# An adaLN block on one core: attention one slot earlier, norms on ScalarE, the residual on VectorE, x1 through DRAM

## The chip, the core and the metric

One core of a Trainium2 chip runs the whole program. The metric is the device time of one execution in microseconds (us); the median of several executions counts. TensorE (PE) multiplies, VectorE (DVE) does elementwise work and row statistics, ScalarE (ACT) evaluates functions and copies, GpSimd (POOL) does elementwise work in SBUF, SyncE (SP) issues the DMAs.

## What is computed

Sixteen batches of a 512 x 512 tile go through one adaLN block. Cut to what matters:

```python
h = layernorm(x) * (1 + ca) + sa
z = layernorm(h, gamma, beta)
Q, K, V = split(z @ W_in + b_in)              # K and V then get a rotary turn
A = 0.5 * sum_s(K/|K| * V/|V|) + 0.5
x = x + ga * ((A * Q) @ W_out + b_out + h)    # this is x1
h = layernorm(x) * (1 + cb) + sb              # this is h2
x = x + gb * (fwht(silu(h @ W1.T) * (h @ W3.T)) @ W2.T)
```

D is 512, the hidden width H is 2048. Each product of matrices is made as three f16 products (high x high, high x low, low x high), so every operand is split into a high and a low half.

## The kernel before

A batch is four tiles of 128 rows (t = 0 to 3). The hidden width is 16 slices of 128 (j = 0 to 15), and the program is built of **slots**, one for each j. In slot j, TensorE does the feed-forward part of batch i and, mixed in, pieces of the attention of batch i+1:

- `up(i, j)`: 24 matmuls of 512 columns into `gate_ps` (first 12) and `lin_ps` (last 12);
- the pieces of `PIECE_A[j]`; then `down(i, j-1)`, 12 matmuls into the four accumulators `acc`; then the pieces of `PIECE_B[j]`.

A piece is 4 transposes (`z1T`, `h2T`, one per row tile) or 12 matmuls (`V`, `K`, `Q`, `O`) into one of two PSUM banks. `BANK0` and `BANK1` list in which order the pieces use their bank; a piece waits until the one before it in its bank was read (`bank_free`). A use of column sums, `A`, is strewn into `down` of slot 9.

The engines follow the same slots, each in program order:

- **ScalarE** `hidden`: silu of `gate_ps` into `hid` (L1012), later the f16 high half of `hid` (L1014). In `attend`: high halves and squares.
- **VectorE** `hidden`: `hid` times `lin_ps` (L883), which frees `lin_ps`. Then `attend(j)`, the attention steps of the slot: statistics of x and h in slots 1 to 3 (`x_stats`, `modulate`), the normalized rows `norm_h` (L727) and the low half of the transposed rows `z1_lo` (L731, frees the bank of `z1T`) in slots 2 to 7, then in slots 5 to 8 `take` V, `take` K (L740) and `products`, which ends with an eleven-step rsqrt on two columns. Slots 9 to 11 scale the Q tiles (L786), 11 to 13 add the attention to x (`residual`), 12 to 15 normalize x1 (L811), scale it (L820, four strips of 128 columns a tile) and copy the result to `h2t` (L878). `finish` at the end of slot 15 adds the feed-forward result into `xb`, tile by tile.
- **GpSimd** `hidden_lo`: low half of `hid` (L1121), which `down` waits for. Also the residual's first three passes over each tile (L1083 to L1085), the cross products of the rotary turn, the low half of h2 (L1100), and in the prologue the steps of W2's Hadamard transform (L247).
- **SyncE** waits in slot 0 for `move` (a VectorE copy of x1 from `xa` to `xb`), loads the next x into `xa` and the modulation rows, and stores `xb`.

Batch 0's attention runs alone in the **prologue**, together with the splitting of the weights. `Fori(0, 15)` is the loop over i; the last batch's feed-forward part stands behind it.

Of the kernel before, what the change touches and what calls it, by code (L numbers as in the profile page):

```python
# [33 lines left out]
P = 128  # L34
# [26 lines left out]
PIECE_A = {4: ["z1T0"], 5: ["z1T1", "V0"], 6: ["z1T2", "V1"], 7: ["z1T3", "V2"], 8: ["V3"], 9: ["Q0"],  # L61
           10: ["Q2"], 11: ["Q3"], 12: ["O1"], 13: ["O3"], 14: ["h2T1"], 15: ["h2T3"]}
PIECE_B = {5: ["K0"], 6: ["K1"], 7: ["K2"], 8: ["K3"], 10: ["Q1"], 11: ["O0"], 12: ["O2"],
           13: ["h2T0"], 14: ["h2T2"]}

A_SLOT = 9
# [13 lines left out]
CHAIN = LN_STEPS + 2 * (2 + LN_STEPS + 1) + T * (5 + RSQRT_STEPS) + 3 + T + 2 * LN_STEPS + 1  # L80

POOL_CHAIN = T * (2 + 3)


def adaln_block(nc, X, W_in, b_in, W_out, b_out, gamma, beta, W1, W2, W3, cond, wmod,
                ident_dram, hadamard_dram, cos_dram, sin_dram, out):
    mod_rows = nc.dram_tensor("mod_rows", [B, 4, D], F32, kind="Internal").ap()

    with ExitStack() as ctx:
# [34 lines left out]
        ss = sb("ss", [P, 2])  # L124
# [8 lines left out]
        gscale = sb("gscale", [P, C])  # L133
        gcol, bcol = sb("gcol", [P, C]), sb("bcol", [P, C])
# [44 lines left out]
        x_in, mod_in, gb_in, stored = map(sem, ("x_in", "mod_in", "gb_in", "stored"))  # L179
# [17 lines left out]
        gated, final, moved, h2_ready = map(sem, ("gated", "final", "moved", "h2_ready"))  # L197
        z1_ready, z1_hi, resid = map(sem, ("z1_ready", "z1_hi", "resid"))
        squares, cross, prod_ready = map(sem, ("squares", "cross", "prod_ready"))
# [10 lines left out]
        def freed(eng, name, b):  # L210

            k = 0 if name in BANK0 else 1
            uses = (BANK0, BANK1)[k]
            eng.wait_ge(bank_free[k], b * len(uses) + uses.index(name) + 1)

# [44 lines left out]
        def _(sp):  # L260
# [45 lines left out]
            def step(i, more):  # L306
                if more:
                    sp.wait_ge(moved, i + 1)
                    sp.dma_start(xa[:], x_view[i + 1]).then_inc(x_in, 16)
                    load_mods(sp, i + 1)  # L310
                for t in range(T):
                    sp.wait_ge(final, i * T + t + 1)
                    sp.dma_start(out_view[i, t], xb[:, t]).then_inc(stored, 16)
                if more:
                    load_gb(sp, i + 1)

            with sp.Fori(0, B - 1) as i:
                step(i, True)
            step(B - 1, False)
# [4 lines left out]
        def _(pe):  # L324
# [87 lines left out]
            def up(i, j):  # L412
                if j == 0:
                    pe.wait_ge(h2_ready, i + 1)
                for w, ps, read, filled in ((0, gate_ps, silu_done, gate_done), (1, lin_ps, hid_done, lin_done)):
                    if j:
# [4 lines left out]
            def down(i, j, a_of=None):  # L421
# [3 lines left out]
                for t in range(T):  # L425
                    w = [w2t[:, :, h, j, :] for h in range(2)]
# [6 lines left out]
                    if a_of is not None:  # L433
                        a_sums(a_of, t)

            def a_sums(b, c):

                if c == 0:
                    pe.wait_ge(bank_free[0], b * len(BANK0) + BANK0.index("A"))
                    pe.wait_ge(prod_ready, (b + 1) * T)  # L440
                ins = pe.matmul(bank_of("A")[:, c:c + 1], prod[:, 0, c], ones_col[:], start=True, stop=True)
                if c == C - 1:
                    ins.then_inc(bank_full[0], 1)

            def piece(name, b):
# [6 lines left out]
                if name.startswith("z1T"):  # L452
# [12 lines left out]
                elif name[0] == "Q":  # L465
                    freed(pe, "z1T3", b)
# [8 lines left out]
            def slot(j, i, b):  # L475
# [5 lines left out]
                a_of = b if j == A_SLOT else None  # L481
                if i is not None and j:
                    down(i, j - 1, a_of)
                elif a_of is not None:
                    for c in range(C):
                        a_sums(b, c)
# [3 lines left out]
                if i is not None and j == J - 1:  # L490
                    down(i, j)
# [14 lines left out]
            pe.wait_ge(w2_lo, C * C)  # L506
            with pe.Fori(0, B - 1) as i:
                for j in range(J):
                    slot(j, i, i + 1)
            for j in range(J):  # L510
                slot(j, B - 1, None)


        @block.vector
        def _(dve):
            k_chain = [0]
            counts = {}
# [7 lines left out]
            def link(b, ins):  # L525
# [3 lines left out]
                dve.wait_ge(chain, b * CHAIN + k_chain[0])  # L529
# [59 lines left out]
            def prep_win():  # L589

                for c in range(C):
# [6 lines left out]
                    if c == 1:  # L598
                        dve.wait_ge(q_norms, 1)
                        done(dve.tensor_reduce(col(N_Q), acc[3][:], AX.X, ALU.max), q_bound)  # L600
                dve.wait_ge(wout_hi, C)
# [41 lines left out]
            def prep_w2(m):  # L643

                if m == 0:
# [3 lines left out]
                    done(dve.tensor_reduce(bound[:, 7:8], ab[:], AX.X, ALU.max), w2_bounds)  # L649
# [7 lines left out]

                    done(dve.scalar_tensor_tensor(col(QB2), col(N_Q), float(D), bound_all[:, 2:3], ALU.mult, ALU.add))
# [541 lines left out]
```

## Time and profile before

| what | us |
|---|---|
| median of three runs | 3047.06 (3042.19 to 3049.12) |
| the profiled execution | 3037.81 |
| its span | 3035.8 |
| PE busy in it | 2830.8 (93%) |
| DVE busy | 1821.8 (60%) |
| POOL busy | 879.1 (29%) |
| ACT busy | 630.8 (21%) |

The granted TensorE clock is 0.981 of full speed over the span. A busy PE is no measure of idle room by itself: matmuls overlap, each is drawn about 0.38 us long, and they start closer together than that. So the rows on which the prediction rests are starts, waits and the time of single instructions in one pass of the loop.

### The profile page before, as it was taken

How to read it: one execution, taken by the hardware profiler on the slowest of the kernel's cores; microseconds unless marked ns; L12 is line 12 of the kernel's file. 1: busy time of each engine (PE TensorE's matmuls, PEld its weight loads, DVE VectorE, ACT ScalarE, POOL GpSimd, SP SyncE). 2: the span in 40 equal slices, each digit the busy share in tenths (PEclk: the TensorE clock that was granted, in tenths of full speed). 3: DMA queues.
4: the chain of work that ended last, by engine and by line, in shares of the span. 5: the costliest groups of instructions: out<-in, count | busy, mean ns of one | idle time of the engine just before them, and what ended most of it. 6: DMA issues, size and time to landing. Idle time of an engine off the chain costs nothing.

```text
span 3035.8 us, 40185 instructions
## 1 busy us (share of the span) xinstructions
PE 2830.8 (93%) x13268; PEld 1324.5 (44%) x13268; DVE 1821.8 (60%) x4474; ACT 630.8 (21%) x1142; POOL 879.1 (29%) x822
## 2 busy tenths in 40 slices
PE   6458999999999999999999999999999999999999
PEld 2233444444444444444444444444444444444444
DVE  5977657465655747565574756557474655747431
ACT  5322212111121211112121111212111221211111
POOL 1553314132231413233141313224131331414111
PEclk9678999999999999999999999999999999999999
DMA  7100010010101001010100101010010101001000
GB/s 269 70 15 25 1 43 1 1 43 1 43 1 43 1 1 43 1 43 1 43 1 1 43 1 43 1 43 1 1 43 1 43 1 43 1 3 40 1 18 14
DMA packets 39631, 78.14 MB, mean 26 GB/s; under 512 B 4368, under 2 KB 5648, under 8 KB 38880
## 3 DMA queue, kind: packets, MB, share of 16 engines
q1 hardware_dynamic: 39392, 75.02, 7.0%
q8 instruction: 141, 2.31, 0.3%
q14 instruction: 98, 0.80, 0.1%
HBM read 58.10 MB, written 16.91 MB: 25 GB/s over the span
## 4 chain that ended last, share of the span: by engine, by line
PE 49%; DVE 20%; issue 13%; POOL 5%; DMA 4%; ACT 2%; DVEq 0%; SPq 0%; POOLq 0%; ACTq 0%
PE bank L407 5%; PE bank L408 5%; PE bank L409 5%; PE gate_ps L407 4%; PE gate_ps L408 4%; PE gate_ps L409 4%; PE lin_ps L409 4%; PE lin_ps L407 4%; PE lin_ps L408 4%; PE acc L428 3%; PE acc L429 3%; PE acc L430 3%; DMA xa<-in_L_attn_X 3%; DVE hid L883 2%; DVE rs_t L687 2%
## 5 line engine op out<-in xcount | busy, mean ns | idle before, releaser
L1121 POOL TENSOR_TENSOR hl<-hid,hl 128x512 f16<-128x512 f32 x256 | 316.5, 1236 | 1591.0 <-ACT hl L1014 1591.0
L883 DVE SCALAR_TENSOR_TENSOR hid<-lin_ps,u,hid 128x512 f32<-128x512 f32 x256 | 191.6, 748 | 435.0 <-PE lin_ps L409 414.2
L407 PE MATMUL gate_ps<-h2t,w 128*128 128x512 f16 x1024 | 389.3, 380 | 18.4 <-issue 13.6
L407 PE MATMUL lin_ps<-h2t,w 128*128 128x512 f16 x1024 | 388.5, 379 | 10.3 <-DVE hid L883 10.0
L409 PE MATMUL gate_ps<-h2t,w 128*128 128x512 f16 x1024 | 389.4, 380 | 6.7 <-issue 6.7
L408 PE MATMUL gate_ps<-h2t,w 128*128 128x512 f16 x1024 | 389.2, 380 | 0.0
L428 PE MATMUL acc<-w2t,hl 128*128 128x512 f16 x1024 | 388.1, 379 | 0.2 <-POOL hl L1121 0.2
L409 PE MATMUL lin_ps<-h2t,w 128*128 128x512 f16 x1024 | 388.2, 379 | 0.0
L408 PE MATMUL lin_ps<-h2t,w 128*128 128x512 f16 x1024 | 388.2, 379 | 0.0
L430 PE MATMUL acc<-w2t,hl 128*128 128x512 f16 x1024 | 388.1, 379 | 0.0
L429 PE MATMUL acc<-w2t,hl 128*128 128x512 f16 x1024 | 388.1, 379 | 0.0
L1014 ACT ACTIVATE hl<-hid 128x512 f16<-128x512 f32 x256 | 161.2, 629 | 949.5 <-DVE hid L883 949.5
L1012 ACT ACTIVATE hid<-gate_ps,u 128x512 f32<-128x512 f32 x256 | 175.6, 686 | 723.9 <-PE gate_ps L409 657.7
L407 PE MATMUL bank<-win,z1t 128*128 128x512 f16 x512 | 196.9, 384 | 76.5 <-DVE z1t L731 76.5
L408 PE MATMUL bank<-win,z1t 128*128 128x512 f16 x512 | 196.3, 383 | 0.0
L409 PE MATMUL bank<-win,z1t 128*128 128x512 f16 x512 | 196.1, 383 | 0.0
L407 PEld LDWEIGHTS gate_ps<-h2t,w 128*128 128x128 f16 x1024 | 101.5, 99 | 139.9 <-issue 21.2
L407 PEld LDWEIGHTS lin_ps<-h2t,w 128*128 128x128 f16 x1024 | 100.2, 98 | 134.9 <-DVE hid L883 17.1
L740 DVE SCALAR_TENSOR_TENSOR kt<-bank,cols,bias_k 128x512 f32<-128x512 f32 x64 | 48.0, 751 | 184.5 <-PE bank L409 184.4
L409 PEld LDWEIGHTS gate_ps<-h2t,w 128*128 128x128 f16 x1024 | 100.3, 98 | 133.4 <-issue 14.7
L409 PEld LDWEIGHTS lin_ps<-h2t,w 128*128 128x128 f16 x1024 | 100.2, 98 | 120.9 <-issue 0.2
L430 PEld LDWEIGHTS acc<-w2t,hl 128*128 128x128 f16 x1024 | 100.1, 98 | 120.9
(217 smaller groups left out, 4154.1 us busy)
## 6 DMA issues: line engine op xcount, KB each, us to landing
xa<-in_L_attn_X SPq DMA_DIRECT2D x16, 1024.0 KB, 5.2
block_out<-xb SPq DMA_DIRECT2D x64, 256.0 KB, 2.5
w2t<-in_L_ffn_W SPq DMA_DIRECT2D x8, 1024.0 KB, 6.5
w<-in_L_wmod SPq DMA_DIRECT2D x6, 1024.0 KB, 13.3
ca<-mod_rows SPq DMA_DIRECT2D x16, 256.0 KB, 5.5
sa<-mod_rows SPq DMA_DIRECT2D x16, 256.0 KB, 5.7
ga<-mod_rows SPq DMA_DIRECT2D x16, 256.0 KB, 5.9
gb<-mod_rows SPq DMA_DIRECT2D x16, 256.0 KB, 4.0
```

What stands on the lines that cost most here:

```text
L407: pe.matmul(ps, lh, rh, start=k == 0, stop=False)
L408: pe.matmul(ps, lh, rl, start=False, stop=False)
L409: ins = pe.matmul(ps, ll, rh, start=False, stop=k == n - 1)
L428: pe.matmul(acc[t][:], a[0], w[0], start=j == 0, stop=False)
L429: pe.matmul(acc[t][:], a[0], w[1], start=False, stop=False)
L430: ins = pe.matmul(acc[t][:], a[1], w[0], start=False, stop=j == J - 1)
L687: link(b, dve.tensor_tensor(tv, yv, yv, ALU.mult))
L740: dve.scalar_tensor_tensor(dst[:], bank_of(f"{name}{t}")[:], col(U_IN), bias[:], ALU.mult, ALU.add)\
L883: dve.scalar_tensor_tensor(hid[:], lin_ps[:], u3[:, j:j + 1], hid[:], ALU.mult, ALU.mult).then_inc(hid_done, 1)
L1012: act.activation(hid[:], gate_ps[:], ACT.Silu, scale=u1[:, j:j + 1]).then_inc(silu_done, 1)
L1014: act.activation(hl[:, j % 2, 0], hid[:], ACT.Copy).then_inc(hi_done, 1)
L1121: pool.tensor_tensor(hl[:, j % 2, 1], hid[:], hl[:, j % 2, 0], ALU.subtract).then_inc(lo_done, 1)
```

## The change

All attention steps move to earlier slots, and some move to another engine:

- `z1T0`, `z1T1` stand in slot 2 and `z1T2`, `z1T3` in slot 3, two in each bank, behind `down`; V and K go to slots 4 to 7, the column sums become a piece `A0` of slot 8, and Q, O and h2T follow one slot earlier. Slot 15 has no piece any more.
- `norm_h`, `norm_x1` and the scaling of Q and of h2 become ScalarE activations (Identity with a scale and a bias column; VectorE makes the bias columns `nb_h`, `nb_x1`).
- The first three residual passes go from GpSimd to VectorE (`residual_start`), and the low half of h2 too (`h2_low`). `products` loses its rsqrt; this is `weigh`, which runs one slot later, behind V and the residual of that slot.
- `x_stats` reads the next x in slot 15, ahead of `hidden` (`attend_early`), and its remaining steps run in slot 0.
- x1 is written to DRAM tile by tile after `residual`, and read back into `xb`; `move` is gone. The next x is loaded once the last tile of x1 is normalized.
- `down(i, 15)` and `finish(i)` go to slot 0 of the next pass. The first slot stands ahead of the loop, which now runs slots 1 to 15 and then slot 0; one more batch stands behind it.
- In the prologue the scales of Q are made earlier.

The banks, and TensorE:

```diff
-BANK0 = ["z1T0", "z1T1", "K0", "z1T2", "K1", "z1T3", "K2", "K3", "A", "Q1", "O0", "O2", "h2T0", "h2T2"]
-BANK1 = ["V0", "V1", "V2", "V3", "Q0", "Q2", "Q3", "O1", "O3", "h2T1", "h2T3"]
+BANK0 = ["z1T0", "z1T2", "K0", "K1", "K2", "K3", "A0", "Q1", "Q3", "O1", "O3", "h2T1", "h2T3"]
+BANK1 = ["z1T1", "z1T3", "V0", "V1", "V2", "V3", "Q0", "Q2", "O0", "O2", "h2T0", "h2T2"]
...
             def down(i, j):
...
                 pe.wait_ge(lo_done, i * J + j + 1)
                 for t in range(T):
+                    if j == 0:
+                        pe.wait_ge(final, i * T + t + 1)
...
                 if i is not None and j:
-                    down(i, j - 1, a_of)
...
+                    down(i, j - 1)
+                elif i is not None and not first(i, j):
+                    down(i - 1, J - 1)
```

SyncE:

```diff
+                if b < B:
+                    for t in range(T):
+                        freed(sp, f"O{t}", b)
+                        sp.dma_start(x1_rows[b, :, t], xa[:, t]).then_inc(spilled, 16)
+                    if b + 1 < B:
+                        sp.wait_ge(z2_ready, (b + 1) * T)
+                        sp.wait_ge(spilled, 16 * T * (b + 1))
+                        load_x(b + 1)
```

VectorE, which runs `attend_early`, `hidden`, `finish` of the batch before in slot 0, and `attend`:

```diff
+                if j == 0:
+                    moments(b, T, 0, mv_x, r_x)
+                    centre(b, 0)
+                if j == 3:
+                    z1_lo(b, 0)
+                if j == 15 and not (isinstance(b, int) and b == last):
+                    x_stats(b, b + 1)
...
+                if j == 1:
+                    modulate(b, 0)
+                    centre(b, 2)
+                if j == 2:
+                    modulate(b, 2)
+                if j == 3:
+                    z1_lo(b, 1)
+                    residual_start(b, 0)
+                    z1_lo(b, 2)
+                    z1_lo(b, 3)
                 if 4 <= j < 4 + T:
...
+                    take(b, j - 4, "V", vt, bias_v)
+                    if j < 3 + T:
+                        residual_start(b, j - 3)
...
+                    if j > 4:
+                        weigh(b, j - 5)
+                    take(b, j - 4, "K", kt, bias_k)
+                    products(b, j - 4)
+                if j == 7:
+                    weigh(b, 3)
```

ScalarE, between the silu and the high half of `hid`:

```diff
+                if j == 2:
+                    norm_h(b, 0)
+                    norm_h(b, 1)
+                if j == 3:
+                    norm_h(b, 2)
+                    norm_h(b, 3)
+                if j == 12:
+                    norm_x1(b, 0)
+                    norm_x1(b, 1)
```

How the instructions stand, on TensorE around the third tile's transposes (`bank0<-ident,hbuf`). Before, in slot 6, they stand between `up` and V1 (`bank1<-win,z1t`), and K1 follows in their own bank 12 matmuls of `down` later:

```order
L409 MATMUL lin_ps<-h2t,w13 128x512
L450 REGISTER_ALU
L453 REGISTER_ALU
L455 MATMUL bank0<-ident,hbuf 128x128 x4
L450 REGISTER_ALU
L407 MATMUL bank1<-win,z1t 128x512
```

Now, at the end of slot 3, behind `down`:

```order
L452 MATMUL acc3<-w2t,hl 128x512
L461 REGISTER_ALU
L468 REGISTER_ALU
L470 MATMUL bank0<-ident,hbuf 128x128 x4
L461 REGISTER_ALU
L468 REGISTER_ALU
L470 MATMUL bank1<-ident,hbuf 128x128 x4
L437 REGISTER_ALU
L427 MATMUL gate_ps<-h2t,w13 128x512
```

The next thing on TensorE after both transposes is a whole `up`, which does not use their banks.

On VectorE before, from the end of slot 5 into slot 6 (`prod<-prod,wcol` is the last step of `products`):

```order
L762 TENSOR_SCALAR prod<-prod,wcol 128x512
L881 REGISTER_ALU
L883 SCALAR_TENSOR_TENSOR hid<-lin_ps,u,hid 128x512
L730 REGISTER_ALU
L731 TENSOR_TENSOR z1t<-bank,z1t 128x4x128
L208 REGISTER_ALU
L740 SCALAR_TENSOR_TENSOR vt<-bank,cols,bias_v 128x512
```

Now, in the same place of the attention (end of slot 5, slot 6):

```order
L780 TENSOR_TENSOR prod<-kv_tmp 128x128
L898 REGISTER_ALU
L900 SCALAR_TENSOR_TENSOR hid<-lin_ps,u,hid 128x512
L210 REGISTER_ALU
L765 REGISTER_ALU
L767 SCALAR_TENSOR_TENSOR vt<-bank,cols,bias_v 128x512
L752 TENSOR_TENSOR prod<-prod,bias_o 128x512
L546 REGISTER_ALU
L753 TENSOR_TENSOR prod<-prod,ga 128x512
L546 REGISTER_ALU
L754 TENSOR_TENSOR xa<-xa,prod 128x512
```

`hid` follows the products directly, no `z1t` step stands behind it, and the residual passes stand behind V.

On VectorE before, in slot 15 and at its end:

```order
L883 SCALAR_TENSOR_TENSOR hid<-lin_ps,u,hid 128x512
L208 REGISTER_ALU
L820 TENSOR_SCALAR kt<-bank,cbs 128x128 x4
L877 REGISTER_ALU
L878 COPY h2t<-prod 128x4096
L896 REGISTER_ALU
L899 REGISTER_ALU
L900 SCALAR_TENSOR_TENSOR acc<-acc,cols,gb 128x512
```

Now, in slot 15:

```order
L725 ISA
L727 BN_STATS stats<-xa 128x6 x4
L546 REGISTER_ALU
L898 REGISTER_ALU
L900 SCALAR_TENSOR_TENSOR hid<-lin_ps,u,hid 128x512
L894 ISA
L895 COPY h2t<-prod 128x4096
L716 COPY rs_t<-stats 128x1
```

The statistics of the next x (`stats<-xa`) have come in ahead of `hid`, `finish` has gone behind the next slot's `hid`.

## Rows read from the trace of the kernel before

**Rows 1.** Stages: us, busy us of each engine (instructions), PEclk, DMA share, GB/s
```profile
970.00:1147.00 177.00, 171.10 (x811) 79.31 (x808) 108.01 (x271) 33.61 (x60) 49.17 (x48) 1.00 0.06 19
...
2910.00:3036.00 126.00, 119.81 (x555) 53.93 (x552) 18.98 (x25) 20.37 (x31) 18.49 (x16) 0.99 0.04 15
```

**Rows 2.** Waits of PE inside the loop, 265 to 2910: us in total, times, longest
```profile
PE bank L407 <- DVE z1t L731: 50.1, 30, 1.9
PE gate_ps L407 <- issue: 13.6, 14, 1.3
PE lin_ps L407 <- DVE hid L883: 10.0, 10, 1.5
PE gate_ps L409 <- issue: 6.7, 14, 0.8
```

**Rows 3.** Timeline of PE, slots 1 and 6: start, us, instruction, [idle before <-releaser]
```profile
802.24 0.38 PE L428 MATMUL acc<-w2t,hl 128*128 128x512 f16 x1
...
804.83 0.38 PE L407 MATMUL gate_ps<-h2t,w 128*128 128x512 f16 x1
...
855.85 0.39 PE L407 MATMUL bank<-win,z1t 128*128 128x512 f16 x1 [1.45 <-DVE z1t L731]
```

**Rows 4.** Timeline of DVE in the same pass, slots 3 to 6
```profile
823.55 3.21 DVE L718 SCALAR_TENSOR_TENSOR prod<-prod,r_x,sa 128x512 f32<-128x512 f32 x2
...
831.83 0.75 DVE L883 SCALAR_TENSOR_TENSOR hid<-lin_ps,u,hid 128x512 f32<-128x512 f32 x1 [0.20 <-DVE r_h L721]
...
843.64 0.75 DVE L740 SCALAR_TENSOR_TENSOR kt<-bank,cols,bias_k 128x512 f32<-128x512 f32 x1 [3.14 <-PE bank L409]
...
848.32 0.15 DVE L756 TENSOR_SCALAR rs_x<-ss 128x2 f32<-128x2 f32 x1
...
853.17 0.75 DVE L883 SCALAR_TENSOR_TENSOR hid<-lin_ps,u,hid 128x512 f32<-128x512 f32 x1
855.10 0.69 DVE L731 TENSOR_TENSOR z1t<-bank,z1t 128x512 f16<-128x512 f32 x1 [1.18 <-ACT z1t L1028]
```

**Rows 5.** Groups of DVE, 441 to 2910: count | busy us, mean ns | idle before
```profile
L727 DVE TENSOR_SCALAR hbuf<-prod,mv_h,r_h 128x512 f32<-128x512 f32 x56 | 56.5, 1031 | 0.5
...
L820 DVE TENSOR_SCALAR vt<-bank,cbs 128x128 f32<-128x128 f32 x112 | 38.2, 404 | 6.0 <-PE bank L459 4.3
...
L786 DVE TENSOR_SCALAR vt<-bank,au,ab 128x512 f32<-128x512 f32 x42 | 34.0, 810 | 30.8 <-PE bank L409 25.8 <-DVE ab L778 3.5
...
L747 DVE TENSOR_TENSOR prod<-kt,vt 128x256 f32<-128x256 f32 x56 | 23.8, 425 | 1.9
...
L749 DVE TENSOR_TENSOR kv_tmp<-kt,vt 128x128 f32<-128x128 f32 x56 | 15.6, 278 | 0.0
```

**Rows 6.** Groups of ACT and of POOL, the same stretch
```profile
L1028 ACT ACTIVATE z1t<-bank 128x512 f16<-128x512 f32 x56 | 32.4, 578 | 0.0
...
L1121 POOL TENSOR_TENSOR hl<-hid,hl 128x512 f16<-128x512 f32 x224 | 278.4, 1243 | 1387.0 <-ACT hl L1014 1387.0
```

**Rows 7.** Timeline of DVE in slot 15
```profile
961.42 0.75 DVE L883 SCALAR_TENSOR_TENSOR hid<-lin_ps,u,hid 128x512 f32<-128x512 f32 x1 [3.81 <-PE lin_ps L409]
...
965.38 1.23 DVE L878 COPY h2t<-prod 128x4096 f16<-128x4096 f16 x1 [1.93 <-POOL prod L1100]
```

**Rows 8.** The chain that ended last: start, us, what; two of its pieces
```profile
263.47 0.43 PE gate_ps L409
...
977.74 5.13 DMA xa<-in_L_attn_X
```

**Rows 9.** Timeline of the prologue: DVE, POOL, ACT, DVE
```profile
152.60 2.26 DVE L689 SCALAR_TENSOR_TENSOR r_kv<-rs_t,r_kv 128x2 f32<-128x2 f32 x1
...
234.33 4.65 POOL L247 TENSOR_TENSOR w2t<-xb 128x1024 f32<-128x1024 f32 x2
...
244.47 0.69 ACT L1005 ACTIVATE w2t<-acc,cols 128x512 f16<-128x512 f32 x1 [0.17 <-PE acc L401]
...
261.15 1.23 DVE L878 COPY h2t<-prod 128x4096 f16<-128x4096 f16 x1 [1.93 <-POOL prod L1100]
```

More of the change, by code:

```diff
@@ L214, in freed, with first @@
             eng.wait_ge(bank_free[k], b * len(uses) + uses.index(name) + 1)
+        def first(i, j):
+            return isinstance(i, int) and i == 0 and j == 0
         def bank_of(name):
@@ L451, in piece @@
                 t = int(name[-1])
-                if name.startswith("z1T"):
+                if name == "A0":
+                    pe.wait_ge(prod_ready, (b + 1) * T)
+                    for c in range(C):
+                        ins = pe.matmul(ps[:, c:c + 1], prod[:, 0, c], ones_col[:], start=True, stop=True)
+                elif name.startswith("z1T"):
                     pe.wait_ge(z1_ready, b * T + t + 1)
@@ L505, in _ @@
                     prep_w2(W2_SLOTS.index(j))
-            pe.wait_ge(w2_lo, C * C)
-            with pe.Fori(0, B - 1) as i:
-                for j in range(J):
+            slot(0, 0, 1)
+            with pe.Fori(0, B - 2) as i:
+                for j in range(1, J):
                     slot(j, i, i + 1)
+                slot(0, i + 1, i + 2)
+            for j in range(1, J):
+                slot(j, B - 2, B - 1)
             for j in range(J):
                 slot(j, B - 1, None)
+            down(B - 1, J - 1)
         @block.vector
@@ L916, in _, with both @@
             assert k_chain[0] == CHAIN, (k_chain, CHAIN)
-            with dve.Fori(0, B - 1) as i:
-                k_chain[0] = 0
-                for j in range(J):
-                    hidden(i, j)
-                    if j == 0:
-                        move(i)
-                    attend(j, i + 1)
-                finish(i)
+            dve.wait_ge(w2_lo, C * C)
+            dve.sem_inc(final, T)
+            def both(j, i, b):
+                if j == 0:
+                    k_chain[0] = 0
+                attend_early(j, b)
+                hidden(i, j)
+                if j == 0 and not first(i, j):
+                    finish(i - 1)
+                attend(j, b)
+            both(0, 0, 1)
+            with dve.Fori(0, B - 2) as i:
+                for j in range(1, J):
+                    both(j, i, i + 1)
+                both(0, i + 1, i + 2)
+            for j in range(1, J):
+                both(j, last - 1, last)
             for j in range(J):
-                hidden(B - 1, j)
+                hidden(last, j)
                 if j == 0:
-                    move(B - 1)
-            finish(B - 1)
+                    finish(last - 1)
+            finish(last)
         @block.scalar
@@ new lines, in z1_high, with square @@
+            def z1_high(b, t):
+                full(act, f"z1T{t}", b)
+                act.activation(z1t[:, 0, :, tile(t)], bank_of(f"z1T{t}")[:].rearrange("p (c k) -> p c k", k=P), ACT.Copy)\
+                   .then_inc(z1_hi, 1)
+            def square(b, name, t, k, src):
+                freed(act, f"{name}{t}", b)
+                if k:
+                    act.wait_ge(squares, 2 * (b * T + t) + 1)
+                act.activation(junk[:], src[:], ACT.Square, accum_out=ss[:, t, k:k + 1]).then_inc(squares, 1)
@@ L1062, in _, with both @@
                     prep_w2(W2_SLOTS.index(j))
-            with act.Fori(0, B - 1) as i:
-                for j in range(J):
-                    hidden(i, j)
-                    attend(j, i + 1)
+            def both(j, i, b):
+                silu(i, j)
+                attend_early(j, b)
+                high(i, j)
+                attend(j, b)
+            both(0, 0, 1)
+            with act.Fori(0, B - 2) as i:
+                for j in range(1, J):
+                    both(j, i, i + 1)
+                both(0, i + 1, i + 2)
+            for j in range(1, J):
+                both(j, B - 2, B - 1)
             for j in range(J):
-                hidden(B - 1, j)
+                silu(B - 1, j)
+                high(B - 1, j)
         @block.gpsimd
```

369 lines of the change are left out of this document (174 added, 195 removed).

## The prediction

> **What bounds the kernel now.** I read the stages first: in one pass of the loop PE is busy 171 of 177 us, DVE 108, POOL 49, ACT 34, at a granted clock of 1.00 [rows 1]. So the loop is bound by PE, and what can be had is PE's waiting. The list of PE's waits inside the loop names all of it [rows 2]: 30 waits, two in each of 15 passes, for `z1_lo` on VectorE (50.1 us), 10 for `hidden` (10.0 us), and 14 pairs at the loop's back edge that nothing releases ("issue", 13.6 and 6.7 us). No other wait is there. The waits look smaller than they are: 12 matmuls take 804.83 - 802.24 = 2.59 us, 0.216 each, but each is drawn 0.38 long [rows 3], so a pause of TensorE costs 0.16 us more than the idle time that the row names. The 40 waits for VectorE therefore cost 60.1 + 40 x 0.16 = 66.5 us, and the back edges 20.3 us and something.
>
> Why VectorE is late: K is taken at 843.64, the next `hid` step comes at 853.17, 9.5 us later, and `z1_lo` behind it at 855.10; TensorE's K1 starts at 855.85 behind an idle 1.45 us [rows 3, 4]. Between K and `hid` VectorE is never free: products until 848.32, then the chain of small rsqrt steps [rows 4]. The third kind is the same thing in slot 3: `modulate` of two tiles holds `hid` until 831.83, and two of its passes take 3.21 us together there, where a pass over 512 columns takes 0.75 elsewhere [rows 4]; GpSimd works on the residual at that time.
>
> **The change, slot by slot.** I write times from the start of `up` in a slot. `up` takes 24 x 0.216 = 5.2 us, so `lin_ps` is ready and `hid` can start at 5.4; `lin_ps` is wanted again 2.6 us into the next slot. Plain slots last 36 x 0.216 = 7.8 us, those with two pieces of 12 matmuls 12.9. No matmul is added or taken away, so the only question is which waits stand afterwards.
>
> *z1T.* The transposes stand at the end of slots 2 and 3, the first V at 5.2 us of slot 4. What must lie in between: ScalarE's high half (0.58 a tile, [rows 6]) and VectorE's `z1_lo` (0.69, [rows 4]) of the last tile, behind three residual passes. A residual pass over 512 columns has no row; 256 columns take 0.43 and 128 take 0.28 [rows 5], so 0.72 by the slope. In slot 3 that gives `hid` to 6.1, `z1_lo`, three passes to 9.1, or 10.3 if a GpSimd pass of 1.24 [rows 6] holds them, then two `z1_lo` to 11.7, which is 3 us into slot 4. Two us are left. The wait of 50.1 us goes.
>
> *V and K.* Behind K there are only the take and the products, 848.32 - 843.64 = 4.7 us [rows 4]; `hid` of the next slot is released 5.3 us after K is ready. Behind V (taken by 8.7 us) come three residual passes, to 11, and `weigh`, 853.17 - 848.32 = 4.9 us with the contention that the row contains [rows 4], to 16. K would then be taken 3 us late, and `hid` would start at 16 + 4.7 - 12.9 = 7.8 of its slot in place of 5.4; `lin_ps` is wanted 12.9 + 2.6 = 15.5 us after that slot's start. No wait for `hid` is left.
>
> *Statistics.* `modulate` of tiles 0 and 1 runs in slot 1 and that of 2 and 3 in slot 2, without the residual on GpSimd beside it. It needs about 6.5 us then. The second ends about 5 us into slot 3, ScalarE's two norms by 6.2, the third transpose stands at 7.8. That is 1.6 us of room, the smallest of this half.
>
> *VectorE in sum.* Taken away per batch: 4 x 1.03 (`norm_h`), 4 x 0.81 (Q), 16 x 0.40 (h2) [rows 5], 13.7 us, and the norm of x1 and `move` besides. Added: 12 x 0.72 and four low halves of 0.69 [rows 4], 11.4. It stays near 108 of 177.
>
> *ScalarE.* It takes 12 activations of about 0.6 [rows 6] and 16 strips of 128 columns, which have no row: at most 0.58 each, as for 512 columns, at least 0.2 by proportion with a start; I take 0.3. That is 10 to 16 us more on an engine that is busy 34. The Trainium skill, "VectorE: DVE Perf Modes", section "The TRN2 errata", gives 172 cycles of ScalarE's 1.2 GHz ahead of the columns for a PSUM source, thus 0.25 us for a strip by estimate; no run here shows it, and the sum would be the same. What is queued behind these on ScalarE is the high half of `hid`, for which GpSimd and then `down` wait; `down` stands 5.2 us or more into the next slot, which leaves 4 us. Even at 0.58 a strip the last h2 tile is ready 3 us into slot 15. So nothing is added.
>
> *The end of the pass.* Slot 15 has only `down` behind `up`. After `hid` (5.4) the copy to `h2t` takes 1.23 [rows 7] and ends at 7.4, the next `up` stands at 7.8: 0.4 us of room where there was a whole piece and one more `down`. It holds if the next x's statistics (four passes, 2.8 us at 0.69) are through before 5.4. The x load is issued about 10 us into slot 13 and takes 5.1 [rows 8], so x is there in the middle of slot 14. Its queue, SyncE's, has only the four x1 stores ahead of it, issued slots before. `finish` in slot 0 starts at 6.1, eight passes of 0.69 to 0.75 [rows 4] end at 11.9; `down` wants them at 7.8 + 5.2 = 13 at the earliest. The read of x1 has a whole pass of time. Nothing added.
>
> *Back edges.* Fourteen before, thirteen and an entry now; I count them as unchanged.
>
> *Prologue.* Two things, against each other. Behind the last Hadamard step (it ends at 238.98) and its last ScalarE copy (245.16) the attention's tail took until the copy to `h2t` ended at 262.38, 17.2 us [rows 9]; now half of that tail (the last O, the first norms) lies ahead of the Hadamard step, but the load of the next x (5.1, [rows 8]) and its statistics stand ahead of that copy. Two norms and one h2 tile on ScalarE before the load is issued (some 3.4), the load, 2.8 and 1.23 come to some 12.5: 4.7 gained, up to 8 if ScalarE is quick. On the other side VectorE gets 12 x 0.72 = 8.6 us more work ahead of the W2 bounds on which GpSimd's last Hadamard steps wait, less what GpSimd's absent residual no longer costs it: a step that takes 0.16 elsewhere took 2.26 beside GpSimd [rows 9]. So from -8 to +8; I take 0.
>
> The Trainium skill has a rule that speaks against the residual's move: "SBUF — State Buffer", section "SBUF: two separate sides", says that VectorE, for an operation with two SBUF inputs, and GpSimd share a port pair by an exclusive lock. The 2.26 agrees. By it a residual pass and `hidden_lo` can each hold the other for up to 1.24 us [rows 6]. Here GpSimd is through with `hidden_lo` at about 8.1 us of a slot, when the residual starts at 8.7; only slot 3 overlaps, and that is in the sum above.
>
> **Sum.** Profiled execution 3037.8 - 66.5 = 2971.3 us. Its time lies 9.3 us below the median of the runs shown, 3047.06, so 2980.5 for the median.
>
> **Rivals.**
>
> *New waits take part of it.* The rooms of 1.6 us (third transpose) and 0.4 us (`h2t`) are the two that could fail; for the O pieces the chain Q, y, O keeps the length it had, with ScalarE in VectorE's place. If `modulate` keeps the 1.7 us that GpSimd cost its two passes [rows 4] in both slots, TensorE waits 3.4 - 1.6 = 1.8 us a pass, 27 us in 15: 3007. For it: `modulate` runs beside `hidden_lo` as before, and the lock that the Trainium skill states (above) would hold it there. Against: in slot 3 of the rows the residual was the larger part.
>
> *The waits are taken but not given back.* If the load or the DRAM round trip sets a new pace of the pass equal to the old, the time stays at 3047. Against: each has many us of room above. The load would have to take over 10 us in place of 5.1.
>
> *The clock gives it back and more.* Fewer pauses could cost TensorE its clock. At the lower of its two levels (1.2 GHz) a matmul takes 0.43 us, as in the first pass [rows 8], against 0.216. The loop has 15 x 768 = 11,520 of them. From 66.5 / 0.214 = 311 slow ones on the gain is gone; with one in twenty at the lower level the loss is 576 x 0.214 = 123 us: 2980 + 123 = 3103. Against it: the last stretch, 126 us with no pause worth naming, ran at 0.99, the loop at 1.00 [rows 1].
>
> **How the numbers follow.** The forecast (2966 to 2998, with the prologue's 8 us either way and a few us of scatter between runs) has a chance of 0.80, part of it lost (2998 to 3035) 0.12, nothing won 0.05, slower 0.03. A difference under 0.2%, 6 us, is about what cannot be told from none. Faster by more than that: 0.92; within: 0.05; slower: 0.03. The range reaches from the forecast's lower end to the priced part of the first rival: 2966 to 3007.
>
> **What would show it.** In the list of PE's waits `z1t` and `hid` are gone from the loop, the "issue" pairs stand, and PE is busy the whole of a pass of about 172 us. VectorE's `hid` follows `lin_ps` without delay in slots 4 to 7. The rivals would show as waits of the `z1T` transposes for ScalarE's norm, of `gate_ps` for the copy to `h2t`, or as a PEclk under 1.00 in the loop. The prediction is wrong if an in-order queue that I walked has a delay longer than its room, or if the prologue loses more than 8 us.

## The result and the profile after

The changed kernel takes 2947.91 us (median of 4 runs, 2947.65 to 2948.78) against 3045.09 us for the kernel before on the same chip: a ratio of 0.968 (95% interval 0.967 to 0.969), 97 us faster. The forecast was 2980.5 us in a range of 2966 to 3007: the direction was right, and the gain was 33 us larger than forecast, outside the range. The profiled execution took 2948.78 us, 89.0 less than the one of before.

The stages of the changed kernel: one pass of the loop, and the last batch (us, busy us of each engine (instructions), PEclk, DMA share, GB/s):

```profile
943.05:1113.11 170.06, 170.06 (x809) 79.75 (x808) 94.01 (x261) 48.48 (x88) 28.95 (x33) 1.00 0.09 31
2814.00:2941.00 127.00, 126.85 (x588) 57.20 (x586) 18.82 (x27) 21.07 (x32) 18.69 (x17) 1.00 0.06 19
```

Against [rows 1], TensorE is busy in all of a pass, which is 170.06 us long. The list of TensorE's waits that answers to [rows 2], from 262.5 to 2910, has one line left, ahead of the loop:

```profile
PE gate_ps L427 <- DVE h2t L895: 8.3, 1, 8.3
```

So the waits for `z1t` and `hid` are gone, as forecast. But the two lines "issue" at the back edge are gone as well, which the prediction had counted as unchanged. What belongs to them is found in two other views. The first is that of the line with the loop (`pe.Fori`), the branch: count, shortest/median/longest in ns, first and last start in us. Before, and after:

```profile
L507 PEldq COMPARE_BRANCH  x15: 76/3452/3870, 436.0 to 2902.6; - x15
```

```profile
L519 PEldq COMPARE_BRANCH  x14: 76/208/243, 436.9 to 2647.7; - x14
```

It held TensorE's sequencer, the part that hands instructions to the engine, for some 3.45 us a pass before (the median), and holds it for 0.21 now. (It also gives the mean pass: (2902.6 - 436.0) / 14 = 176.2 us before, (2647.7 - 436.9) / 13 = 170.1 after. The table below is made this way.) The second view is the DMA queues of a whole pass, before (967.9 to 1144.3) and after (943.05 to 1113.1): packets, MB, share.

```profile
q1 hardware_dynamic: 1680, 3.15, 5.1%
q8 instruction: 9, 0.15, 0.3%
q14 instruction: 6, 0.05, 0.1%
```

```profile
q1 hardware_dynamic: 2400, 5.24, 8.8%
q14 instruction: 6, 0.05, 0.1%
```

The queue q8 brings TensorE's instructions, in packets of 16,384 bytes; counted in the trace, some 256 instructions of TensorE pass from one packet to the next outside the loop. Before, each pass of 1685 instructions fetched 9 such packets anew; after, none of the 13 passes fetches one, though the body has 4 instructions more. Over the whole execution it is 141 packets before and 22 after.

### The profile page after: what moved, and what is told of

The parts are those of the page before. It is cut to its first block, busy times and chain, and to the rows that moved or that the text cites. A ratio compares the mean times of both kernels' runs of the same rounds, so it can differ in the third digit from the quotient of the medians.

```text
span 2947.0 us, 39675 instructions
## 1 busy us (share of the span) xinstructions
PE 2820.9 (96%) x13268; PEld 1329.1 (45%) x13268; DVE 1625.4 (55%) x4330; ACT 867.8 (29%) x1590; POOL 546.7 (19%) x566
## 4 chain that ended last, share of the span: by engine, by line
PE 92%; DVE 5%; issue 2%; ACT 0%; POOL 0%; DMA 0%; SPq 0%; POOLq 0%; DVEq 0%; ACTq 0%
PE gate_ps L427 8%; PE gate_ps L428 7%; PE gate_ps L429 7%; PE lin_ps L429 7%; PE lin_ps L427 7%; PE lin_ps L428 7%; PE acc L450 7%; PE acc L452 7%; PE acc L451 7%; PE bank L427 7%; PE bank L429 7%; PE bank L428 7%; PE bank L470 1%; PE bank L474 1%; DVE w L652 1%
## 5 line engine op out<-in xcount | busy, mean ns | idle before, releaser
L427 PEld LDWEIGHTS lin_ps<-h2t,w 128*128 128x128 f16 x1024 | 100.3, 98 | 121.0 <-issue 0.3
L428 PEld LDWEIGHTS lin_ps<-h2t,w 128*128 128x128 f16 x1024 | 100.2, 98 | 120.9 <-issue 0.2
L429 PEld LDWEIGHTS lin_ps<-h2t,w 128*128 128x128 f16 x1024 | 100.2, 98 | 120.8
```

What stands on the lines that cost most here:

```text
L427: pe.matmul(ps, lh, rh, start=k == 0, stop=False)
L428: pe.matmul(ps, lh, rl, start=False, stop=False)
L429: ins = pe.matmul(ps, ll, rh, start=False, stop=k == n - 1)
```

## Experiments

First the edge: what made it free? Two theories stood against each other: where the loop's body lies among the blocks of 256 instructions in which the program is fetched (one packet each, called a **line** here), or where the back edge stands in the order of work. The first four kernels differ from their parent only in fulfilled waits, put into TensorE's program at 4 us, where it is idle for 14 us. They move the loop's body through the program and leave the order of the work as it was:

```diff
             prep_c()
+            for _ in range(96):
+                pe.wait_ge(ident_in, 16)
             prep_bias()
```

(96 calls make 48 instructions; the numbers in the names are instructions.)

**before_plus48.** 

> The kernel before, with 48 more instructions on TensorE (waits that are long fulfilled) at 4 us, where TensorE is idle for 14 us; the loop and its order are untouched. They only move the loop's body by 48 instructions in the program. Theory 'program lines': TensorE's instructions come in packets of 16,384 bytes, one for each 256 instructions executed; the body of 1685 instructions begins 6 before such a border, lies in 8 lines and is fetched anew each pass (9 packets a pass); 48 further on it begins 42 behind a border, lies in 7 lines, and is kept. The packets of TensorE's instruction queue fall from 141 to some 20, the two waits named 'issue' at the back edge vanish, and with them 20.3 + 28 x 0.16 = 24.8 us: 3045 - 25 = 3020 (3014 to 3026). Rival 'place of the edge': the back edge was cheap in the changed kernel because it moved from behind a late `down` to between two slots without a wait; then nothing changes here, 3045 (3041 to 3050), 141 packets.

Measured: 3020.0 us (3017.0 to 3022.6), ratio 0.993 (0.991 to 0.995) to 3043.0. The view of the branch, the queue, and TensorE's waits from 265 to 2880:

```profile
L509 PEldq COMPARE_BRANCH  x15: 76/208/243, 435.7 to 2882.0; - x15
```

```profile
q8 instruction: 16, 0.26, 0.0%
```

```profile
PE bank L407 <- DVE z1t L733: 50.1, 30, 1.9
PE lin_ps L407 <- DVE hid L885: 14.9, 14, 1.3
```

48 instructions that do nothing, outside the loop, make the kernel before 23 us faster. The packets are gone and both "issue" lines with them, while the edge stands where it stood. The theory of the place falls as an explanation of the packets. The waits for `hid` grew from 10.0 to 14.9 us, most likely since the pauses at the edge had covered a part of them.

**after_plus112.** 

> The changed kernel, with 112 more such waits on TensorE at the same place; the loop and its order are untouched. Its body of 1689 instructions begins 31 behind a border of 256 and lies in 7 lines; 112 further on it begins 143 behind it and lies in 8. Theory 'program lines': 9 packets a pass come back, some 140 in all in place of 22, and the back edge costs about what it cost before, 24.8 / 14 = 1.8 us a pass, 13 passes, 23 us: 2948 + 23 = 2971 (2964 to 2978). Rival 'place of the edge': 2948 (2945 to 2951), and 'issue' stays absent from the list of TensorE's waits in the loop.

Measured: 2951.3 us (2948.8 to 2953.5), where 2971 was expected. Branch, queue, and a timeline of TensorE behind its first branch:

```profile
L521 PEldq COMPARE_BRANCH  x14: 83/3514/3834, 440.8 to 2652.4; - x14
```

```profile
q8 instruction: 139, 2.28, 0.3%
```

```profile
440.85 0.38 PE L428 MATMUL lin_ps<-h2t,w 128*128 128x512 f16 x1
...
444.30 0.38 PE L452 MATMUL acc<-w2t,hl 128*128 128x512 f16 x1
444.52 0.38 PE L427 MATMUL gate_ps<-h2t,w 128*128 128x512 f16 x1
```

All packets came back and the branch takes 3.5 us again, but TensorE does not stop: the sequencer issued the branch at 440.8, with 17 matmuls (440.85 to 444.30) still to run, 3.7 us of work. The first branch stands 3.9 us later than in the changed kernel; that is the cost of the added waits in the prologue, and about the whole difference. In the kernel before the first branch, at 436.0, goes out with 12 matmuls left, as `down` of slot 15 starts:

```profile
436.00 0.38 PE L428 MATMUL acc<-w2t,hl 128*128 128x512 f16 x1
...
438.38 0.38 PE L430 MATMUL acc<-w2t,hl 128*128 128x512 f16 x1
439.74 0.39 PE L407 MATMUL gate_ps<-h2t,w 128*128 128x512 f16 x1 [0.98 <-issue]
...
441.90 0.38 PE L408 MATMUL gate_ps<-h2t,w 128*128 128x512 f16 x1
442.55 0.39 PE L409 MATMUL gate_ps<-h2t,w 128*128 128x512 f16 x1 [0.27 <-issue]
```

12 matmuls are 2.6 us, 0.9 short of 3.45; and after 11 matmuls of the new pass a second pause follows, where the next line of the program begins: it is there some 3.1 us after the branch is through (436.0 + the median 3.45 = 439.45, to 442.55), 2.9 to 3.7 over the passes of these kernels, 3.2 in the middle.

**after_plus48.** 

> The changed kernel with 48 more such waits at the same place: the control for the two others. The body then begins 79 behind a border and still ends in the seventh line (79 + 1689 = 1768 of 1792). Theory 'program lines': nothing changes, 2948 (2945 to 2951), about 22 packets. If the added waits by themselves cost something, it shows here.

Measured: 2949.4 us (2948.4 to 2952.4), 22 packets, branch 0.21 us, first branch at 438.0 (1.1 later). The control holds.

So I formed a theory with two covers, 'lines and lead' in what follows: the body is kept if it lies in 7 lines; if it lies in 8 it is fetched anew, and what is lost is the time of the fetch less the matmuls that are issued ahead (the lead).

**after_plus219.** 

> The changed kernel with 219 more fulfilled waits on TensorE at 4 us, so that its loop's body stands to the borders of 256 instructions as that of the kernel before does: 8 lines, and a border 23 instructions into the body. It is fetched anew each pass. What is asked is why 112 more instructions brought the 9 packets a pass back but only 1.8 us. Theory 'lines and lead': the loop's branch holds TensorE's sequencer for 3.3 to 3.7 us while its target is fetched; in the changed kernel it is issued 17 matmuls (3.6 us) ahead of the engine, which covers that, in the kernel before 12 (2.4 us), since `down` of slot 15 waits just ahead of it. The second line, 23 instructions on, takes some 3.2 us from there, of which 11 matmuls cover 2.4: 0.8 us a pass, 13 passes, 11 us: 2949 + 11 = 2960 (2955 to 2966). Rival 'lines alone': what matters is that border close behind the body's start, and the whole 1.8 us a pass comes back, 23 us: 2972 (2967 to 2978). Rival 'nothing': 2951, as with 112.

Measured: 2985.4 us (2981.7 to 2988.6), more than any of the three. The first branch is 8.9 us late (445.8), and a pass takes (2682.5 - 445.8) / 13 = 172.05 us, 2.0 more than 170.06. TensorE's waits in the loop and its timeline at one edge:

```profile
PE gate_ps L429 <- issue: 21.7, 13, 2.3
```

```profile
964.61 0.39 PE L427 MATMUL gate_ps<-h2t,w 128*128 128x512 f16 x1
...
965.48 0.38 PE L428 MATMUL gate_ps<-h2t,w 128*128 128x512 f16 x1
967.58 0.38 PE L429 MATMUL gate_ps<-h2t,w 128*128 128x512 f16 x1 [1.72 <-issue]
```

By the loop's time alone, the rival "lines alone" (1.8 us a pass) is nearer than mine (0.8). The rows say why both are off: there is one pause a pass and not two. The first one stays covered by 17 matmuls; the second is long because the line ends after 5 matmuls here, not after the 11 on which both estimates stood. 3.2 - 5 x 0.216 = 2.1 us. So the lead by itself does not make the edge free: with a line border this close behind the body's start, 2.0 us a pass are lost.

**after_edge_back.** The edge goes back to its old place, on TensorE alone:

```diff
                 if i is not None and j:
                     down(i, j - 1)
-                elif i is not None and not first(i, j):
-                    down(i - 1, J - 1)
...
+                if i is not None and j == J - 1:
+                    down(i, j)
...
-            slot(0, 0, 1)
-            with pe.Fori(0, B - 2) as i:
-                for j in range(1, J):
+            for j in range(J):
+                slot(j, 0, 1)
+            with pe.Fori(1, B - 1) as i:
+                for j in range(J):
                     slot(j, i, i + 1)
-                slot(0, i + 1, i + 2)
...
```

> The changed kernel with one part undone on TensorE alone: `down(i, 15)` stands at the end of slot 15 again and the loop runs from slot 0 to 15, so the back edge comes right behind that `down`; the first batch stands ahead of the loop. The body lies in 7 lines. `lo_done` of slot 15 comes 0.5 us after that `down` would start, which TensorE has to wait for: 0.6 us in 15 passes, 9 us. 'Lines and lead' and 'lines alone': the body is kept, so the edge is free for both: 2948 + 9 = 2957 (2951 to 2962), some 25 packets. Rival 'place alone': the edge costs its 1.8 us a pass wherever it stands behind a late `down`: 2980.

Measured: 2967.9 us (2966.4 to 2971.0), 11 us over the expectation; 22 packets, branch 0.21 us. TensorE waits as forecast for `lo_done`, and also for `z1t`, 0.25 us a pass, which I had not seen:

```profile
PE acc L450 <- POOL hl L1185: 5.6, 14, 0.4
PE bank L470 <- DVE z1t L755: 3.0, 12, 0.3
```

There is no "issue". Of the 1.27 us by which a pass is longer these two explain 1.0 (0.16 added to each). "Place alone" had expected 2980 from the edge; the edge itself is free here.

**after_edge_back_plus167.** 

> The same with 167 more fulfilled waits on TensorE at 4 us: 8 lines, and a border 23 instructions into the body, as in the kernel before. 'Lines and lead': both covers are gone, the body is fetched anew and the branch is issued only some 12 matmuls ahead, so the 24.8 / 14 = 1.8 us a pass of the kernel before come back in 13 passes: 23 us over the one without the 167, about 2980 (2974 to 2986), some 140 packets, and 'issue' is back in the list of TensorE's waits. If the lead doesn't count: as much as the 219 instructions cost the changed kernel.

Measured: 3036.4 us (3033.1 to 3040.8), 68 us over the one without the 167 where 23 were expected: enough to lose nearly the whole gain of the change. 140 packets, branch 3.66 us. TensorE's waits from 608 to 2906, a timeline, and two stretches of the same pass:

```profile
PE gate_ps L427 <- issue: 46.4, 26, 2.5
```

```profile
1141.25 0.38 PE L452 MATMUL acc<-w2t,hl 128*128 128x512 f16 x1
1143.01 0.39 PE L427 MATMUL gate_ps<-h2t,w 128*128 128x512 f16 x1 [1.38 <-issue]
...
1143.45 0.38 PE L429 MATMUL gate_ps<-h2t,w 128*128 128x512 f16 x1
1146.26 0.50 PE L427 MATMUL gate_ps<-h2t,w 128*128 128x512 f16 x1 [2.43 <-issue]
1146.55 0.63 PE L428 MATMUL gate_ps<-h2t,w 128*128 128x512 f16 x1
1146.98 0.63 PE L429 MATMUL gate_ps<-h2t,w 128*128 128x512 f16 x1
```

```profile
1146.20:1149.60 3.40, 3.34 (x9) 1.20 (x10) 0.00 (x0) 0.00 (x0) 0.00 (x0) 0.53 0.02 5
1150.00:1160.00 10.00, 10.00 (x48) 4.51 (x46) 5.77 (x9) 2.01 (x3) 1.16 (x1) 1.00 0.27 101
```

Both pauses are back, two in each pass; the second comes after 3 matmuls, so it is longer than in the kernel before. Behind them the matmuls stand 0.43 us apart and the granted clock is 0.53, the lower of the two levels; this is so, for 7 to 12 matmuls, in 10 of the 13 passes. The pauses are 46.4 + 26 x 0.16 = 50.6 us, 3.9 a pass, and 8 slow matmuls are 8 x 0.214 = 1.7, in 10 of 13 passes 1.3 in the mean: together 5.2 us a pass, and the passes are 5.3 us longer.

The four kernels whose body is fetched anew, with the same two terms (3.5 us for the branch and 3.2 for the next line, less 0.216 us for each matmul that is there to run):

| kernel | matmuls left at the branch | matmuls before the line ends | worked out, us a pass | measured |
|---|---|---|---|---|
| before | 12 | 11 | 0.9 + 0.8 | 24.8 / 14 = 1.8 |
| after_plus112 | 17 | many | 0 + 0 | 0.1 |
| after_plus219 | 17 | 5 | 0 + 2.1 | 2.0 |
| after_edge_back_plus167 | 12 | 3 | 0.9 + 2.6, and the clock's 1.3 | 5.3 |

The two terms are read from these same traces, so the table shows that one account fits all four; it is no forecast. The sums fit better than the parts: in the kernel before, the rows have 13.6 / 14 + 0.16 = 1.1 us for the first pause and 6.7 / 14 + 0.16 = 0.6 for the second.

Next, which part of the change took the other waits?

**before_weigh_later.** The rsqrt chain and the weighting behind it alone, in the kernel before; `weigh` is the end of `products`, made a step of its own:

```diff
+                if 5 < j < 5 + T:
+                    weigh(b, j - 6)
                 if 5 <= j < 5 + T:
                     take(b, j - 5, "V", vt, bias_v)
...
                     products(b, j - 5)
+                if j == 8:
+                    weigh(b, 3)
```

> The kernel before with one thing of the change alone: on VectorE the chain of small rsqrt steps and the weighting of the products of tiles 0 to 2 run one slot later, behind the next `hid` and the next `z1_lo`, in place of ahead of them. TensorE's order, ScalarE's and GpSimd's work are untouched; no step is taken from VectorE. Theory 'one chain': K1 and K2 waited for `z1_lo` because `hid` stood behind that chain; with the chain behind them the 30 waits for z1t go, 50.1 + 30 x 0.16 = 55 us, the 10 waits for hid after `modulate` stay: 3045 - 55 = 2990 (2980 to 3000). Rival 'load': VectorE was late because it had too much to do between the pieces, and what is moved one slot later delays V and K there in its turn; at most 20 us are gained, 3025 to 3045.

Measured: 2979.5 us (2977.7 to 2980.3), ratio 0.979 (0.977 to 0.981). The waits for `z1t` are gone, all 30; what is left from 265 to 2880:

```profile
PE gate_ps L407 <- issue: 14.4, 14, 1.3
PE lin_ps L407 <- DVE hid L890: 10.7, 11, 1.9
PE gate_ps L409 <- issue: 8.2, 14, 0.8
```

A pass falls from 176.2 to (2844.9 - 427.3) / 14 = 172.7 us, 49 us in 14 passes, and the first pass is 4.7 us shorter: 54 us against the 55 expected. The first `up` also starts 4.1 us earlier, which was not expected and not looked into; with it the time lies just below the expected range. One move of a few small steps is worth more than half of the whole change, with no work taken from VectorE.

**before_weigh_plus48.** 

> The kernel before with the two small edits that were measured apart: the rsqrt chain and the weighting one slot later, and 48 more instructions ahead of the loop. If the two are independent the gains add: 3043 - 63.5 - 23 = 2956.5 (2950 to 2963). It leaves TensorE's 11 waits for hid (10.7 us + 11 x 0.16 = 12.5 us) in the loop; the changed kernel's 2948 would then be these two and the waits for hid. If the wait that was removed had covered part of the edge, less than the sum.

Measured: 2955.3 us (2951.3 to 2957.7). The gains add.

**before_three.** A third small move, of the statistics behind `hid`:

```diff
                 if j == 2:
                     modulate(b, 0)
+                    h_stats(b, 0)
...
                 if j == 4:
+                    h_stats(b, 2)
                     norm_h(b, 2)
```

(`modulate` now ends ahead of `layernorm_stats`, which is `h_stats`.) 

> The kernel before with the two small edits of the run ahead (rsqrt chain one slot later, 48 more instructions ahead of the loop) and a third: on VectorE the row statistics of h of tiles 2 and 3 run in slot 4, behind `hid`, in place of slot 3, ahead of it. In the run ahead TensorE waited in every pass once for that `hid`: 14.9 us in 14 waits from pass 2 on. Theory 'three waits': nothing else stands in TensorE's way in the loop, so 14.9 + 14 x 0.16 = 17 us go: 2955 - 17 = 2938 (2933 to 2945), 10 us below the changed kernel, with norms, residual and x1 where they were. Rival 'load': the moved statistics (4.3 us) delay the next `hid` or z1T in slots 4 to 6 by as much, and the time stays at 2950 to 2957.

Measured: 2935.2 us (2933.8 to 2938.9), ratio 0.965 (0.963 to 0.967). TensorE has no wait in the loop, and from 250 to 2800 only this one is listed, ahead of it:

```profile
PE gate_ps L407 <- DVE h2t L892: 4.8, 1, 4.8
```

A pass takes (2798.7 - 421.4) / 14 = 169.8 us. This version beats both kernels: the changed one by 12.8 us, most of it in the prologue, where the first `up` stands at 251.22 in place of 262.94. Why it comes that much earlier was not looked into; in the loop the two are within 0.3 us a pass.

Last, three parts of the change, each undone alone in the changed kernel.

**after_weigh_early.** `weigh(b, j - 4)` right behind `products(b, j - 4)`. 

> The changed kernel with one part undone: on VectorE the rsqrt chain and the weighting stand in the same slot as the products again, ahead of the next `hid`. In the kernel before, moving that chain alone was worth some 55 us of waits for z1t. Theory 'either is enough': here z1T and all its halves are through before the first V, so a late `hid` holds nothing up: `hid` starts some 2.8 us late, and `lin_ps` is wanted 10 us after it. 2948 (2945 to 2953), no wait of TensorE in the loop. Rival 'the chain's place is what the change lives on': waits for hid come back in slots 5 to 8, 1 us in each of 4 slots a pass, 60 us: 3008.

**after_norms_vector.** `norm_h` as in the kernel before (L727), behind `modulate` in slots 1 and 2; ScalarE's calls are gone. 

> The changed kernel with one part undone: the four normalized rows of h (z1T's input) are made on VectorE again, right behind their statistics, in place of ScalarE. 4 x 0.8 = 3.2 us more on VectorE in slots 1 to 3. Theory 'order': in the changed kernel the low half of the last z1T tile ends at 978.28 and V0 starts at 981.06, 2.8 us of room; 1.6 us of rows in slot 2 push the residual behind it, so at most some tenths are missing: 2948 (2945 to 2958). Rival 'engine': the rows' place on ScalarE is needed, VectorE runs into V0 and `hid` of slot 3: 2 us a pass, 30 us: 2978.

**after_residual_gpsimd2.** `residual_start` on GpSimd, in slots 3 to 6 behind `hidden_lo`. 

> The changed kernel with one part undone: the residual's first three passes run on GpSimd again, behind `hidden_lo` of slots 3 to 6. VectorE loses 12 x 0.7 = 8.4 us a pass of its own work, GpSimd gets some 4 x 4.6 us. Theory 'order': both engines have room, GpSimd is through at about 13.8 us of slots of 12.9, the cross products come 1 us later, and `hid` behind the products still starts 5 us ahead of where `lin_ps` is wanted: 2948 in the loop, up to 8 us more in the prologue, where GpSimd also makes the last Hadamard steps: 2948 (2945 to 2958). Rival 'lock': GpSimd's passes stretch VectorE's beside them, as 3.21 us for two passes of 0.75 in the kernel before, and the waits of the first rival of the prediction come, 1.8 us a pass: 2975.

Measured: 2956.1, 2952.0 and 2953.4 us. None has a wait of TensorE in the loop, and the mean pass is 170.05, 170.07 and 170.05 us. What they lose, 8, 4 and 5 us (7.0, 3.3 and 3.1 by the profiled executions; the first time is 3 us above its expected range), lies ahead of the loop, where the first `up` stood at 262.94: it starts at

```profile
269.72 0.61 PE L427 MATMUL gate_ps<-h2t,w 128*128 128x512 f16 x1 [8.56 <-DVE h2t L892]
```

with the first, and at 265.76 and 266.19 with the others. In the loop ScalarE's norms, VectorE's residual and the late weighting can each be spared once z1T is early. Whether the order of the slots is enough with all three undone at once was not tried. (The changed kernel was not run again beside these three and before_three; the kernel before took 3043.3 us beside them and 3045.1 beside the changed one.)

## Why the prediction was wrong, step by step

The step that failed is the one sentence on **back edges**: "Fourteen before, thirteen and an entry now; I count them as unchanged." They cost 20.3 + 28 x 0.16 = 24.8 us before and nothing after. I had read "issue" as a property of a loop, and it was one of where this loop's body lay in the program and of what stood right ahead of the branch. The change altered both as a side effect. The edge moved behind a `down` that waits for nothing, with 17 matmuls issued ahead of it; that alone is enough where the first line of the body is long (after_plus112), but not where it ends after 5 matmuls (after_plus219, 2.0 us a pass). And the body moved to a place where it is kept; before_plus48 shows that this alone would have done. That the place fell out so was luck: with 219 idle instructions ahead of the loop the same change takes 2985.4 us, near the 2980.5 forecast, of which the back edge costs 26 and the later start of the loop 9.

The second part of the miss is the step from the profiled execution to the median. I added 9.3 us since the runs of before lie that much above their profiled one; those of the changed kernel lie 0.9 below theirs. That makes 10.2 us. The 9.3 was scatter and no constant: the kernel before took 3036.0 to 3049.8 us in all its runs, of which 3037.81 is a low one, and the profiled executions of the other kernels lie from 3 below to 4.5 above their medians. With 24.8 the two terms are 35.0, and with 0.5 lost in the prologue 34.5, against 32.6; some 2 us are not explained. (The last stretch took 2.6 us more, 2941.11 - 2813.71 from the last batch's first `up` to the last matmul, against 124.8 before; but what it holds more are the 12 matmuls of `down` of the batch before, and the first pass no longer has 12 of its own.) Why the runs of before scatter over 7 to 13 us and those of the changed kernel over 1 stays open; the other kernels, with and without the packets, scatter over 1 to 8.

What held:

- **The 66.5 us of waits for VectorE.** All gone. Measured apart, they were 54 us for z1t (before_weigh_later) and (171.04 - 169.81) x 14 = 17 for `hid` (before_three against before_weigh_plus48, where 14.9 us of idle time for `hid` were listed in place of 10.0). The explanation, that the chain of small rsqrt steps stands between K and `hid`, was right and, by before_weigh_later (which moves the weighting along with it), enough by itself for z1t.
- **The rooms.** The third transpose was to have 1.6 us: the norms end at 972.87 (row below), the transposes start at 975.01, 2.1 us. The copy to `h2t` was to have 0.4: it ends at 1112.61 and the next `up` starts at 1113.12, 0.5 us.

```profile
971.35 1.52 ACT L1048 ACTIVATE hbuf<-prod,nb_h,r_h 128x512 f32<-128x512 f32 x2 [0.64 <-DVEq L747]
```

```profile
1111.39 1.22 DVE L895 COPY h2t<-prod 128x4096 f16<-128x4096 f16 x1
```

```profile
975.01 1.04 PE L470 MATMUL bank<-ident,hbuf 128*128 128x128 f32 x8
...
1113.12 0.38 PE L427 MATMUL gate_ps<-h2t,w 128*128 128x512 f16 x1
```

- **V and K.** The prediction let `hid` start 2.4 us late in a slot with K. In slots 4 to 7 of the pass shown it starts 0.04 us behind `lin_ps`, since `weigh` takes 3.0 to 3.5 us there and not the 4.9 of its row, so that K is taken about 1 us late and not 3; only in slot 8, behind the last `weigh`, is it 2.0 late, and nothing waits for it.
- **ScalarE** got 48.5 - 33.6 = 14.9 us a pass, within the 10 to 16, though both prices were low: a norm takes 0.80, not 0.6, and a strip of 128 columns 0.45, not 0.3. The 0.25 that the prediction worked out from the Trainium skill, "VectorE: DVE Perf Modes", section "The TRN2 errata", is far from these rows (busy us, mean ns):

```profile
L1078 ACT ACTIVATE hbuf<-xa,nb_x,r_x 128x512 f32<-128x512 f32 x52 | 40.3, 800 | 0.0
...
L1089 ACT ACTIVATE kt<-bank,cbs 128x128 f32<-128x128 f32 x104 | 38.6, 449 | 0.0
```

- **VectorE** did not stay near 108 us a pass but fell to 94.0. Its own passes next to GpSimd's residual were stretched before ([rows 4], 3.21 us for two, now 1.40). I had not taken that off, nor counted the norm of x1 and `move`, which I named; how the 14 us divide was not worked out. It cost the forecast nothing, as VectorE was not the bound.
- **The prologue** was put at 0 (-8 to +8): the first `up` starts at 262.94 against 262.44. Its two opposite terms were not measured apart, so this does not show that either was right.
- **The clock** stayed at 1.00 in the loop: that rival did not come, nor did new waits.

## What to carry to other kernels

A pause with no releaser at a loop's branch has a price of its own, and it hangs on things that a diff doesn't show: how many lines of the program the body touches, where the first of them ends, and how much work is issued ahead of the branch. Count the instruction packets of one pass before calling it fixed; a few idle instructions ahead of the loop can remove it, and any edit ahead of the loop can bring it back. And before a rewrite, try the smallest move that takes one releaser off the list: here three small moves, one of them 48 idle instructions, did more than moving everything.

## What the runs showed of the hardware

- A loop body of 1685 to 1690 TensorE instructions is fetched anew in every pass (9 packets of 16,384 bytes) or not at all (0), and in the kernel before 48 instructions ahead of it decide which. The Trainium skill, "Runtime: NRT & Kernel Launch", section "Instruction fetch mechanics", says that TensorE's store holds 128 KiB, 2048 instructions, in blocks of 16 KiB and first in, first out, and that a taken branch whose target is not in the current two-page window waits for a fetch. The runs agree with the size if one block ahead of the running one counts, which the 9 packets a pass of a body in 8 blocks suggest and no run set apart: a body in 7 blocks and the next make 8 and stay, a body in 8 and the next make 9 and push the first one out. The same section says that the store is two lines with purely sequential prefetch; for TensorE the changed kernel's 13 passes, whose branches take 0.21 us without a packet, show otherwise.
- The branch itself costs TensorE's sequencer 0.21 us when its target is there and 3.4 to 3.7 when it is not (medians of these kernels), and the line behind the target is there some 3.2 later. The matmuls already issued, 12 to 17 in these kernels, run on meanwhile. That the 12 come from `down`'s wait just ahead fits both places of the edge (in after_edge_back_plus167 that wait ends at 1138.86 and its 12 matmuls are all that is left), but was not tried by itself.
- Two pauses of 1.5 and 2.6 us with 3 matmuls between them (as in the pass shown) were followed by the lower clock level in 10 of 13 passes of after_edge_back_plus167. In after_plus219 the longest single pause, 2.4 us, was followed by it too, in 1 of 13 passes. The two pauses of 0.9 to 1.5 and 0.4 to 1.0 us in the kernel before, 11 matmuls apart, never were.
- 112 and 219 instructions of fulfilled waits, in a stretch in which TensorE is idle for 14 us, made the first branch come 3.9 and 8.9 us later. Why they are not hidden there was not looked into.
